# A small transformer decoder on one core: the head-selector matrix is built behind VectorE's first copy of a small projection

**Profile.** The page is one execution under the profiler, slowest core; times in us unless marked ns, Lnnn a source line. Parts: engine busy times, 40 slices in busy tenths (PEclk is TensorE's granted clock), DMA queues, the critical chain, the costliest instruction groups (busy, mean ns, idle before and its releaser), DMA issues. The chain is left out here.

```text
span 671.7 us, 12876 instructions
## 1 busy us (share of the span) xinstructions
PE 618.6 (92%) x4900; PEld 506.3 (75%) x4900; DVE 439.7 (65%) x1083; ACT 315.9 (47%) x644; POOL 222.6 (33%) x307
## 2 busy tenths in 40 slices
PE   2969898999998899999999998999998999999998
PEld 1557577888887788878666686888886778888887
DVE  4386665466665655555667655666665767888886
ACT  2485434344335333225544444454553475666653
POOL 5110830166567800002102001443558302444430
PEclk9997999799999899999999999999998999999999
DMA  7600300100000011000000003000011022222011
GB/s 204 148 1 0 107 1 1 48 2 1 1 2 25 30 43 47 1 1 1 2 2 1 2 1 97 1 1 2 1 48 48 1 65 79 79 79 80 32 31 32
DMA packets 24829, 22.69 MB, mean 34 GB/s; under 512 B 5809, under 2 KB 20537, under 8 KB 24769
## 3 DMA queue, kind: packets, MB, share of 16 engines
q1 hardware_dynamic: 24768, 21.88, 11.3%
HBM read 20.92 MB, written 0.56 MB: 32 GB/s over the span
## 5 line engine op out<-in xcount | busy, mean ns | idle before, releaser
L1554 ACT ACTIVATE sb_shared<-bank 128x512 f32<-128x512 f32 (+1 forms) x64 | 36.0, 595 | 71.6 <-PE bank L1422 71.6
L3052 PE MATMUL bank<-sb_ff_xt_high,sb_ff_low 128*128 128x512 f32 x128 | 50.9, 398 | 0.0
L3052 PE MATMUL bank<-sb_ff_xt_high,sb_ff_high 128*128 128x512 f32 x128 | 50.6, 396 | 0.0
L3052 PE MATMUL bank<-sb_ff_xt_low,sb_ff_high 128*128 128x512 f32 x128 | 50.1, 391 | 0.0
L1624 DVE TENSOR_REDUCE sb_ca_m<-bank 128x4 f32<-128x512 f32 (+1 forms) x56 | 35.5, 675 | 20.4 <-PE bank L1396 20.4
L1668 DVE TENSOR_TENSOR sb_ca_o<-bank,sb_ca_rinv 128x384 f32<-128x384 f32 (+1 forms) x90 | 46.2, 513 | 3.1
L1662 DVE RECIPROCAL sb_ca_rinv<-bank 128x3 f32<-128x3 f32 (+1 forms) x90 | 15.5, 172 | 46.3 <-PE bank L1445 39.9
L2784 ACT ACTIVATE sb_ca_kt<-bank 128x512 f32<-128x512 f32 x32 | 19.1, 597 | 56.1 <-PE bank L2695 55.8
L1445 PE MATMUL bank<-sb_c_vo,sb_shared 128*128 128x130 f32 x256 | 36.9, 287 | 4.2 <-DVE sb_ca_o L1668 3.4
L1445 PE MATMUL bank<-sb_ca_vo,sb_shared 124*128 124x130 f32 x256 | 35.5, 280 | 3.7 <-DVE sb_ca_o L1668 3.3
L2863 DVE TENSOR_TENSOR sb_ca_o<-sb_ca_kt,bank 128x512 f32<-128x512 f32 x32 | 21.8, 686 | 24.9 <-ACT sb_ca_kt L2784 24.3
(11 more groups left out here) (466 smaller groups left out, 1699.6 us busy)
## 6 DMA issues: line engine op xcount, KB each, us to landing
sb_ca_vo<-cw_t_dram SPq DMA_DIRECT2D x8, 512.0 KB, 3.8
sb_ff_w<-in_L_ffn_w_dram SPq DMA_DIRECT2D x8, 256.0 KB, 2.8
sb_ff_gate_up<-in_L_ffn_w_gate_dram SPq DMA_DIRECT2D x8, 256.0 KB, 3.1
sb_ff_gate_up<-in_L_ffn_w_up_dram SPq DMA_DIRECT2D x8, 256.0 KB, 3.6
sb_ff_down<-in_L_ffn_w_down_dram SPq DMA_DIRECT2D x8, 256.0 KB, 4.0
sb_ff_w<-in_L_ffn_w_dram SPq DMA_DIRECT2D x8, 128.0 KB, 2.8
sb_x<-in_x_dram SPq DMA_DIRECT2D x1, 512.0 KB, 5.0
sb_c_o<-in_L_xattn_w_out_dram SPq DMA_DIRECT2D x1, 512.0 KB, 7.9
```

The costliest lines, as they stand in the source:

```text
L1554: nc.scalar.activation(pt[0:KS, c, :], score_bank(j, c)[0:KS, :], ACT.Exp).then_inc(exp_done, 1)
L3052: mm = nc.tensor.matmul(ps[:, :], wp[p][:, g, t * P:(t + 1) * P], xs[xp][:, cols], start=(q == 0), stop=(q == 2))
```

**Starting point.**

| what | value |
|---|---|
| median of three runs | 677.24 us (675.56 to 677.29) |
| profiled execution | 673.53 us |
| its span | 671.7 us |
| TensorE busy | 618.6 us (92%) |
| VectorE busy | 439.7 us (65%) |
| ScalarE busy | 315.9 us (47%) |
| GpSimd busy | 222.6 us (33%) |
| mean granted TensorE clock | 0.982 |

**Computes.**

```
x = x + _L0_attn_ref(_layernorm(x), ...)           # a state-space mixer
x = x + _L0_xattn_ref(_layernorm(x), ctx_768, ...) # cross attention, 16 heads
x = x + _L0_ffn_ref(_layernorm(x), ...)            # top-2 of 8 experts
x = x + _L1_attn_ref(_layernorm(x), ...)           # self attention with distance bias
x = x + _L1_xattn_ref(_layernorm(x), ctx_768, ...)
x = x + _L1_ffn_ref(_layernorm(x), ...)
```

**Modification.** One line is added in GpSimd's list: before the memset of the selector, GpSimd waits until `small_copied` has reached 1, that is until VectorE has copied the small projection of the first sequence out of PSUM. Nothing else is changed, and no instruction but this wait is added.

More of the change, by code:

```diff
@@ L771, in _ @@
             fold0.gpsimd_ones()
+            pool.wait_ge(small_copied, 1)
             nc.gpsimd.memset(pg.sel[0:32, :, :], 0.0).then_inc(sel_done, 1)
```

**Outcome.** Run time went down by 0.66%.

Over 20 runs each, taken in turn, the kernel before takes 675.55 us in the median (672.49 to 683.44) and the changed one 670.7 us (667.72 to 676.22). The ratio is 0.9934, with a 95% interval of 0.9905 to 0.9962: 4.5 us faster, 2.6 to 6.4. The forecast was 673.4 us, 3.8 us faster, in a range of 671.0 to 676.6. The three runs that the forecast started from had a median 1.7 us above that of the twenty.

The account below looks back on a forecast made before the run. TensorE was taken as the busy engine, but in the first block it waited for VectorE's eighth `xn`, held by GpSimd's selector. Removed hold 3.3 plus rate 0.5, wait and new neighbours 0: 677.24 - 3.8 = 673.4 us, range 671.0 to 676.6.

Parts of the forecast that it names:

- The hold goes, 3.3 us: First block: GpSimd's selector no longer holds VectorE's xn, so the eighth ends 3.08 to 3.37 us earlier; 3.3 taken.
- The eight memsets of ones might hold the sixth: GpSimd's small memsets, 13.56 to 14.17 us, could delay the sixth xn; worst case the gain is 3.08 us.
- the bound: Range for the eighth xn's earlier end: 3.08 us if the ones' memsets delay the sixth, 3.37 if unheld.
- The rest follows: From the eighth transpose to the block's end everything moves along, so 3.3 us of shift reach the end.
- The wait costs nothing: On GpSimd the selector is done at about 25.4 us; the power waits for VectorE until 38.73 anyway: 0.
- No new hold behind the first small copy: Selector beside VectorE's PSUM-reading copies L866 and first two L325, 19.3 to 25.4 us: no slowing, 0; upper bound 5.8 us.
- The rival: GpSimd's selector holds VectorE's PSUM copies as it did xn: 5.8 us lost, 679.2 us; chance 0.05.
- TensorE's rate, 0.5 us: At the projections' start, one more L793 pair at the higher rate gains 0.95 us or 0; half taken.
- The clock at the late pieces: TensorE's late pieces from 50.90 us: fifteen slow products cost 3.0 us; the pattern should stay as it is.
- Neither rival: Low clock lasts twice as long or recurs, 676.4 us, chance 0.12; or the episode doesn't come, 670.4, chance 0.07.
- the first rival: Low clock at the late pieces lasts twice as long or comes elsewhere too: 3.0 us lost, 676.4; chance 0.12.
- The absolute time: Whole kernel: 673.4 us from a 677.24 median; range 671.0 to 676.6, the forecast's own 671.5 to 675.2 (chance 0.70).

Follow-up runs that it names:

- memset_early: Changed kernel with the selector's memset back in front of the wait, only the two selects behind it; ratio 0.9968 to the kernel before.
- two_input_xn: Kernel before, selector unmoved, with xn made by scalar_tensor_tensor, the inverse root as a second SBUF input; ratio 0.9945.
- wait_all_small: Changed kernel with the selector waiting for the eighth small copy instead of the first; ratio 1.0055 to the kernel before.
- ones_late: Changed kernel with the eight memsets of ones behind the wait as well; ratio 0.9963 to the kernel before.
- sel_first: Kernel before with the selector's three instructions ahead of the eight memsets of ones; ratio 0.995.
- sel_before_shift: Kernel before with the selector's three instructions moved ahead of the fourth mask; ratio 1.0054.
- two_input_select: Kernel before with two-SBUF-input xn, the selector's memset ahead of the inverse root's wait and both selects right behind the inverse root; ratio 1.0012.
- the 20 transposes: Transposes of the identity added ahead of TensorE's first wait, in the changed kernel (ratio 0.9941) and in the kernel before (0.9978).

**Why the prediction was right, point by point.**

- *The hold goes, 3.3 us.* Right: 3.38 measured, with the last `xn` ending 2.14 us behind the start of the first (forecast 2.15). memset_early splits it, two_input_xn takes it away by another way.
- *The eight memsets of ones might hold the sixth.* They don't to speak of: 363 ns at most, and 2.14 us with or without them. The better end of the bound, 3.37, was the right one. (The sixth and the seventh end at 15.97 and 16.04 before the change, not both at 15.96, which changes nothing in the sum.)
- *The rest follows.* Right: 3.51 us to the next block.
- *The wait costs nothing.* Right. The power still waits for VectorE, now 9.89 us instead of 18.56. The selector is done at 20.42 + 4.13 = 24.55 and its DMAs go out at 25.55, still behind other issues.
- *No new hold behind the first small copy.* Right, and the reason is what is next to it, not that it is late: in wait_all_small two small SBUF-to-SBUF copies are held for 1.58 and 1.81 us. The rival had the copies from PSUM held, and those never were.
- *TensorE's rate, 0.5 us.* The weakest term. In the profiled execution the first pair takes 1.97 us before and after, the second 1.54 and 1.47, so 0.07 us and not 0.5. Over many runs something like it is there: 4.2 us at equal clock, less the 3.4, leave 0.8. That the low rate at the start is real, and that time saved there reaches the end, is shown: in two_input_xn and ones_late the first pair takes 1.37 and 1.30 us, the second 1.02, and the second small copy comes 1.13 and 1.36 us earlier behind the first `xn` than in the changed kernel. That the change is what shortens it isn't shown. From the end of the last `xn` to the start of that copy it takes 5.81, 5.10, 5.06 and 5.52 us in four kernels whose `xn` are held two or three times (before, sel_first, sel_before_shift, two_input_select), and 5.74, 5.40, 5.80, 4.45, 5.16 and 4.38 in the six profiles without a hold and without the 20 transposes: 5.37 and 5.16 on average, 0.2 us apart in a spread of over 1 us.
- *The clock at the late pieces.* Neither rival came true in the profiled run: the low rate lies in the same place, 15 products from 46.61 on, as the earlier trace rows have it from 50.90. But the two go together less firmly than I wrote. In two_input_xn and ones_late it comes earlier, from about 37 us on, and the stretch to the next block is 48.60 and 48.44 us. Of the 2.12 and 2.28 us that this is less than in the changed kernel, 1.13 and 1.36 were there at the second small copy; so where the low rate falls is worth about 1 us. In the second profile of the changed kernel (50.18 us) it comes twice, once early and once late, but for 8 products each time, so that it is 16 products at the lower rate and not 15; wait_all_small has 19. Of what the first rival feared, an episode more at 3.0 us, no profile shows more than these 4 products, 0.8 us. In rows, the changed kernel first, then two_input_xn (busy time by stretch, the clock is the third number from the end):

```profile
36.00:44.00 8.00, 6.64 (x31) 5.21 (x29) 6.43 (x14) 7.47 (x11) 1.37 (x1) 1.00 0.01 2
44.00:52.00 8.00, 5.76 (x15) 4.22 (x14) 7.76 (x16) 6.66 (x11) 0.00 (x0) 0.63 0.00 0
```

```profile
36.00:44.00 8.00, 6.73 (x17) 5.38 (x18) 6.90 (x14) 5.55 (x10) 0.91 (x1) 0.59 0.00 0
44.00:52.00 8.00, 7.04 (x30) 5.43 (x30) 7.73 (x16) 7.97 (x13) 0.00 (x0) 0.98 0.00 0
```

- *The absolute time.* The range began at 671.0, the forecast's own part of it at 671.5, and the median is 670.7, just under both. The difference was right within 0.7 us (4.5 by the ratio); the base was too high, for 677.24 was a median of three runs out of a spread of 11 us. The Trainium skill ("TensorE: Matmul & The Clock Gate", section "Part 1: The HAM clock gate") has the clock's release vary from run to run; the two profiles of the changed kernel agree, with 1.47 and 1.14 us for the second pair.

Where most of the 5 us between 0.982 and 0.972 lie, the two profiles of the changed kernel show: the first line is of the run with 0.982, the second of the one with 0.972.

```profile
66.00:84.00 18.00, 16.75 (x78) 9.07 (x77) 13.53 (x29) 4.82 (x12) 14.28 (x22) 1.00 0.21 58
```

```profile
66.00:84.00 18.00, 16.76 (x65) 9.97 (x65) 9.55 (x21) 3.50 (x8) 10.50 (x18) 0.72 0.21 56
```

It is the next block, `state_space_mix`, which has the low clock for part of 66 to 84 us in some runs and not in others, with the same instructions. An estimate: a mean of 0.72 in 18 us, at the two levels 1.00 and 0.50, is 10 us at the low one, which cost 5 us. What decides it I haven't found.

**What to carry to other kernels.**

Idle GpSimd time beside a row of VectorE's SBUF-to-SBUF `tensor_scalar` or copies is not free time: each GpSimd instruction of 1.8 to 2 us cost the path 1.5 to 1.8 us here while VectorE had more of them to do, and only two got through between two such instructions. Put such work beside VectorE instructions that read PSUM, or make the VectorE instruction a two-input one if GpSimd only writes; and check what comes next at the new place, since seven copies later the same wait lost 2.3 us of the 4.2 at equal clock, and all of it in the ratio. Compare runs of such a kernel at equal mean clock, but see first that the clock column records its beginning, and look at the mean clock itself too.

**What the runs showed of the hardware that I had not expected.**

- VectorE gets two instructions, not one, through a gap of about 0.15 us between two dependent GpSimd instructions: holds went as 2, 2 and 3 for three, four and five `xn` left.
- A `tensor_scalar` with two pointer scalars takes 0.258 us from start to start in a row, and the same arithmetic with a broadcast second input (2.30 - 0.35)/7 = 0.28: next to nothing for being free of the memset's hold.
- The granted clock's column reads 1.00 where TensorE is slow at the kernel's start (1.97 us for a pair that takes 1.02 later), and 0.50 in the same place once the engine had been fast before.
